# Products of ones in four idle stretches of TensorE at the head of an adaLN attention and FFN kernel

### Which function is being tuned?

```python
# x is 8 x 512 x 256, c is 8 x 256
mod = (silu(c) @ wmod).reshape(8, 6, 1, 256)          # sa, ca, ga, sb, cb, gb
h = layernorm(x) * (1 + ca) + sa
x = x + ga * attention(h, w_in, w_out)
h = layernorm(x) * (1 + cb) + sb
x = x + gb * ffn(h, w_gate_up, w_proj)
# attention: proj = h @ w_in.T, split in q, k, v, a, g; a gated recurrence over
# the tokens (chunks of 64), y = gate * (q * memory) + (1 - gate) * v, y @ w_out.T
# ffn: weights quantised to three values by groups of 64; silu(gate) * up, an rms norm, w_proj
```

### What was edited?

The loop over `WARM` becomes a helper that takes a bank and a count, and the helper is called four more times: with 6, 3, 8 and 3 products. Ahead of the last call TensorE now also waits for `proj_read` at `NM + 8`, as `gate_up(0, 0, 1)` right behind it does. Nothing reads these products; each bank is overwritten by a product with `start=True` or a transpose before it is read again.

```diff
--- before.py
+++ after.py
@@ -1249,8 +1249,12 @@
             for h in range(NC):
                 mm = pe.transpose(turn[0][:, h * B:(h + 1) * B], c_act[:, h * P:(h + 1) * P], ident[0:B, 0:B])
             mm.then_inc(cT_ps, 1)
-            for _ in range(WARM):
-                pe.matmul(ring[3][:, 0:P], ones[:, :], ones[:, :], start=True, stop=True)
+            def keep_busy(bank, count):
+
+                for _ in range(count):
+                    pe.matmul(bank[:, 0:P], ones[:, :], ones[:, :], start=True, stop=True)
+
+            keep_busy(ring[3], WARM)
             pe.wait_ge(cT_ok, 1)
 
             def modulation(n):
@@ -1462,8 +1466,10 @@
                 down(f, (2,), rest)
                 down(f, (3,))
 
+            keep_busy(ring[3], WARM // 2)
             ln_turn1(0)
             modulation(0)
+            keep_busy(ring[3], WARM // 4)
             for j in range(2):
                 turn_win(j)
             turn_modulation(0)
@@ -1505,6 +1511,7 @@
             mm.then_inc(wout_ps, 1)
             pe.wait_ge(qms_ok, 1)
             pe.wait_ge(mod_ok, 3)
+            keep_busy(rows[0], WARM // 2 + 2)
             mean_unit(2, rows)
             pe.wait_ge(h1_act, 2 * NC * 2)
             turn_unit(3, turn)
@@ -1555,6 +1562,8 @@
             pe.wait_ge(wbf_ok, 10)
             query_sums(1)
             pe.wait_ge(wbf_ok, 12)
+            pe.wait_ge(proj_read, NM + 8)
+            keep_busy(ring[2], WARM // 4)
             for m in range(NH):
                 if m == 1:
                     pe.wait_ge(wpk_ok, 3)
```

### What did one profiled run look like?

The page is one execution under the profiler, slowest core; times in us unless marked ns, Lnnn a source line. Parts: engine busy times, 40 slices in busy tenths (PEclk is TensorE's granted clock), DMA queues, the critical chain, the costliest instruction groups (busy, mean ns, idle before and its releaser), DMA issues.

```text
span 408.6 us, 6892 instructions
## 1 busy us (share of the span) xinstructions
PE 382.7 (94%) x2252; PEld 238.0 (58%) x2257; DVE 359.1 (88%) x748; ACT 286.3 (70%) x510; POOL 122.2 (30%) x192
## 2 busy tenths in 40 slices
PE   4879799988899999999999999999999999989995
PEld 4434555633746658555855486458645774548454
DVE  5499989897999699989998999989998998797886
ACT  3468795867486396979777886878697869650491
POOL 4041561062120152406060606060515140451300
PEclk9699899989999999999999999999999999999999
DMA  7993011000000000100010001000100010010001
GB/s 268 394 361 111 1 24 82 2 1 0 2 0 2 1 2 0 53 1 2 2 51 0 0 0 51 0 0 0 51 0 0 0 52 0 0 54 2 29 24 51
DMA packets 13589, 17.07 MB, mean 42 GB/s; under 512 B 488, under 2 KB 12288, under 8 KB 13312
## 3 DMA queue, kind: packets, MB, share of 16 engines
q1 hardware_dynamic: 13568, 16.80, 11.9%
HBM read 12.59 MB, written 4.21 MB: 41 GB/s over the span
## 4 chain that ended last, share of the span: by engine, by line
PE 78%; DVE 6%; ACT 6%; issue 6%; POOL 1%; DMA 1%; POOLq 0%; DVEq 0%; SPq 0%; ACTq 0%
PE ring L1307 25%; PE ring L1373 19%; PE rows L1400 12%; PE ring L1356 7%; PE turn L1287 4%; PE rows L1336 3%; PE ring L1380 2%; PE rows L1259 1%; PE turn L1346 1%; DVE wraw L929 1%; DVE hidden_all L936 1%; ACT xn L625 1%; PE turn L1395 1%; DMA x_all<-in_L_attn_x_dram 1%; ACT hidden_all L505 1%
## 5 line engine op out<-in xcount | busy, mean ns | idle before, releaser
L1373 PE MATMUL ring<-ffn_in,wguT 128*128 128x512 f16 x512 | 115.5, 382 | 3.3 <-DVE wraw L929 1.7
L1373 PEld LDWEIGHTS ring<-ffn_in,wguT 128*128 128x128 bf16 x512 | 49.9, 99 | 64.5 <-ACT wraw L600 4.0
L1307 PE MATMUL ring<-h_hi,win_hi 128*128 128x512 f16 x160 | 60.6, 379 | 1.5 <-ACT hidden_all L490 1.5
L1307 PE MATMUL ring<-h_hi,win_lo 128*128 128x512 f16 x160 | 60.6, 379 | 0.0
L1307 PE MATMUL ring<-h_lo,win_hi 128*128 128x512 f16 x160 | 60.6, 379 | 0.0
L600 ACT ACTIVATE wraw<-ring,now_f 128x512 f32<-128x512 f32 x64 | 43.9, 685 | 23.0 <-PE ring L1373 22.3
L929 DVE SCALAR_TENSOR_TENSOR wraw<-ring,now_f,wraw 128x512 f32<-128x512 f32 x64 | 47.7, 746 | 9.8 <-PE ring L1373 5.7
L1400 PE MATMUL rows<-wprojT,hidden_all 128*128 128x256 bf16 x480 | 55.2, 273 | 0.9 <-DVE hidden_all L936 0.9
L1400 PEld LDWEIGHTS rows<-wprojT,hidden_all 128*128 128x128 f16 x480 | 46.7, 98 | 7.8 <-DVE hidden_all L936 1.7
L936 DVE TENSOR_TENSOR hidden_all<-wraw,hidden_all 128x512 f16<-128x512 f32 x64 | 47.3, 740 | 1.2 <-ACT hidden_all L606 1.1
L606 ACT ACTIVATE hidden_all<-wraw 128x512 f16<-128x512 f32 x64 | 39.8, 622 | 2.1 <-DVE wraw L929 2.0
(11 more groups left out here) (224 smaller groups left out, 708.0 us busy)
## 6 DMA issues: line engine op xcount, KB each, us to landing
x_all<-in_L_attn_x_dram SPq DMA_DIRECT2D x8, 512.0 KB, 9.8
out_dram<-x_all SPq DMA_DIRECT2D x7, 512.0 KB, 3.0
wraw<-in_L_ffn_w_gate_up_dram SPq DMA_DIRECT2D x1, 2048.0 KB, 12.9
gates<-gate_rows_dram SPq DMA_DIRECT2D x2, 1024.0 KB, 4.7
ffn_in<-in_L_wmod_dram SPq DMA_DIRECT2D x3, 512.0 KB, 7.3
wraw<-in_L_ffn_w_proj_dram SPq DMA_DIRECT2D x1, 1024.0 KB, 9.2
recur<-in_L_attn_w_in_dram SPq DMA_DIRECT2D x1, 768.0 KB, 5.5
recur<-in_L_attn_w_in_dram SPq DMA_DIRECT2D x2, 256.0 KB, 5.7
```

The costliest lines, as they stand in the source:

```text
L1307: mm = pe.matmul(ring[n % 4][:, :], w, r[:, h, :], start=(k == 0), stop=(k == 5))
L1373: mm = pe.matmul(ring[2 * ((m + 1) % 2) + which][:, :], wguT[:, h, at:at + P], r[:, h, :], start=(k == 0), stop=(k == 3))
```

### What were the times without the change?

| | before |
|---|---|
| time, median of 3 runs | 411.25 us (410.05 to 411.48) |
| time of the profiled execution | 410.29 us |
| its span | 408.6 us |
| PE busy | 382.7 us (94%) |
| DVE busy | 359.1 us (88%) |
| ACT busy | 286.3 us (70%) |
| PE's share of the chain that ended last | 78% |
| mean granted clock of PE | 0.983 |

### What was predicted before the run?

The prediction took TensorE, where the change acts, to be short of clock and not of work. From 411.25 us it took 2.6 off, added 0.3 and took 0.3 off: 408.65, given as 408.6 us, range 406.5 to 410.8.

### What happened to the run time?

Run time stayed within half a per cent, down by 0.42%.

The kernel with the change took 408.21 us (median of 15 executions, 407.14 to 409.68), the kernel before 409.40 us over the same 15 rounds (408.73 to 411.48). The ratio is 0.9958, 95% interval 0.9942 to 0.9974: faster by 0.42%, which is 1.7 us of 409.4 by the ratio (1.1 to 2.4) and 1.2 us by the two medians. Timed again with other executions of the kernel before, the whole change gave 408.46 against 410.25 us, ratio 0.9950 (0.9928 to 0.9973). The two profiled executions lie further apart: 407.14 against 410.29 us. Why they overstate the gain is part of what follows.

What follows compares the result with a forecast made beforehand.

Steps and rivals of the forecast that it cites:

- The clock holds behind the first six products: At the head, six products inside TensorE's 3.18 us idle stretch leave 1.9 us idle and the granted clock stays up.
- Transposes 1.94 to 1.0 us, modulation product 3.58 to 1.9 us: At the head, the L1287 transposes and L1259 product run at full clock, taking 2.6 us off the path.
- 0.21 us for each product of ones: Cost of inserted products on TensorE: 1.3, 0.6, 1.7 and 0.6 us for the four calls.
- The second call hides behind ScalarE's copy: After the modulation product, three more products run while ScalarE copies; 0.6 us of work, no term in the sum.
- the third in the 2.22 us before L1430: Eight products, 1.7 us, fit into TensorE's idle stretch before L1430; no term in the sum.
- The fourth call costs 0.3 us: Before the gate and up products, three products delay these by 0.6 us, partly hidden by VectorE's scans: plus 0.3 us.
- Minus 0.3 us for other stretches of low clock: Elsewhere in the kernel, other half-clock stretches may shift, taken as minus 0.3 us.
- The sum from 411.25 us: Whole kernel: 411.25 - 2.6 + 0.3 - 0.3 = 408.65 us.
- Slower, at 413.9 us, if the clock fell all the same: Clock falls despite 1.9 us idle, later stretches too, so inserted products overrun: 413.9 us; slower by over 0.5% had 0.06.

### Why was the prediction right, and where it was off?

The main cause of the measured outcome: the six products of ones ahead of the first transposes break up the 3.18 us in which TensorE stood idle, and its clock no longer falls from 2.4 to 1.2 GHz (granted clock 1.00 to 0.50) over the first transposes and the modulation product. With this call alone the kernel took 408.81 and 408.72 us in two runs against 410.36 and 410.11 us before (ratios 0.9959 and 0.9964). With the other three calls and not this one it took 410.11 against 410.36 us, ratio 0.9990, no gain that can be measured. The whole change gives 0.9958 (0.9942 to 0.9974). None of 117 executions without the first call has a span below 406.8 us; 41 of 81 with it have.

The prediction said 408.6 us, 406.5 to 410.8; measured were 408.21 us. It gave 0.60 to "faster by over 0.5%" and 0.34 to "within 0.5%"; the measured 0.42% (0.26 to 0.58) is of the second kind. Point by point:

- *The clock holds behind the first six products, since 2.22 us of idle before L1430 did not cost it.* The outcome is right, the reason doesn't carry: with the third call alone 2.28 us of idle came before a fall, with three products in the first call 2.27 us did not, and with six only 0.4 to 1.1 us were left idle and not the 1.9 us that the prediction reckoned with. Every one of seven traces with a first call of 3, 6 or 12 products has the granted clock at 1.00 until 40 us, and each of four traces without it falls between 9.7 and 11.9 us. The Trainium skill, "TensorE: Matmul & The Clock Gate", section "What's actually happening", gives 1.2 GHz for a TensorE that has been idle and 2.4 GHz for a busy one; the traces agree, with the modulation product at 3.58 us in the low stretch and 1.88 us out of it.
- *Transposes 1.94 to 1.0 us, modulation product 3.58 to 1.9 us, together 2.6 us off the path.* Measured 1.09 and 1.88 us, and the first projection 2.60 us earlier in the traced pair. As the size of the gain over many executions this was too large (1.2 us by the two medians, 1.7 by the ratio, 1.9 by the mean spans of 117 executions without the first call and 81 with it), and it is the term that was mis-sized: the fall in the head was read from one trace as if each execution had it in full. It is as long as 9.7 to 16.5 us in two traces and only 10.3 to 13.7 and 11.8 to 15.2 us in two others, where it costs 1.6 and 1.8 us against 2.8. How often each kind comes was not traced.
- *0.21 us for each product of ones, so 1.3 us for the first six and 1.9 us left idle.* The products were sized nearly right, the idle rest was not: 0.65 us in the trace after. There the twelve records of the six products ran from 8.51 to 10.11 us, 1.60 us. The rest of the shift comes from the twelve products ahead of them. These ended at 7.64 us before (3.27 + 4.37), and after only all eighteen had ended at 10.11 us (3.23 + 6.88), since the products speed up at different moments: the windows show 7 records of them until 6 us and 9 at 6 to 7 us before, 6 or 7 until 8 us and 10 at 9 to 10 us after. It did not matter for the time, since the wait for ScalarE ends at the same 10.6 to 10.8 us, and three products held the clock as well, with 2.27 us left idle.
- *The second call hides behind ScalarE's copy, the third in the 2.22 us before L1430.* Right: the three products of the second call took 0.94 us, and the transposes behind them started at 14.83 us against 14.79 us without them; the eight of the third took 2.02 us and L1430 started at 47.47 us against 47.49 us.
- *The fourth call costs 0.3 us.* Wrong, it costs none: it delays the gate and up products by 0.8 us, but the next ones start at 84.01 us against 83.95 us without it, since they wait for VectorE, which is busy with its scans (2.38 us for two).
- *Minus 0.3 us for other stretches of low clock.* This was a guess that happened to have the right sign for the traced pair (0.6 us more than the head's 2.6). That the inserted calls earned it isn't shown: with six products alone one span was 405.3 us without such a stretch, the other 405.8 us with falls from 42 and 79 us. The 0.5 to 0.6 us belong to the fall near 42 to 44 us; the one near 80 us cost nothing in the pair of before and after. The costly one, near 103 us, was not in the trace of before at all: there TensorE stands idle for 1.67 us ahead of the products of squares, and a fall makes them 3.5 us long in place of 1.9 and the span 1.4 us longer (406.8 against 405.4 us, whole change).
- *The sum from 411.25 us.* That was the median of three executions; over 15 rounds the kernel before took 409.40 us. So it is in part luck that the predicted time lies 0.4 us from the measured one: the base was 1.85 us too high and the gain, put at 2.6 us, was 1.4 us too large against the 1.2 us between the medians, and the two errors offset each other.
- *Slower, at 413.9 us, if the clock fell all the same.* It didn't occur; no execution of the whole change took over 409.68 us.

Why the two profiled executions are 3.2 us apart and the medians 1.2 to 1.8 us: the traced execution after was the fastest of its 15 and had no fall anywhere. Others of the same kernel have spans up to 408.0 us with mean clocks down to 0.987, while the traced execution of before (410.29 us) was a usual one for that kernel.

What stays open, first: whether the kernel before escapes the fall in the head in some executions. 12 of its 93 executions whose clock was recorded beside experiments have a mean clock of 0.996 and spans of 406.8 to 407.1 us. A single fall from 101 us on gives 406.8 us by the trace of the whole change; a single short one in the head would give about 405.3 + 1.6 = 406.9 us. No such execution was traced. None of the 93 reached 0.999; of 27 with the whole change 6 did.

Second: whether the first call holds the clock in every execution. The slowest with 3, 6 or 12 products alone have spans of 408.5 to 408.8 us; the longest that was traced is 407.6 us, with falls from 41 and 102 us and none in the head.

Third: whether calls two to four move the later falls. In the three traces with all three of them no fall begins at 41 to 44 us, and in seven of the eight others one does. The times show no gain from it: the mean span is 406.6 us over 27 executions of the whole change and 406.7 us over 54 with the first call alone.

### What carries over to other kernels?

A filler product on an idle engine pays where two things meet: the clock falls because of that idle stretch, and the work behind it is on the path. Here one of four places had both. At the others the filler was free and gave nothing that could be measured: at the second it ran under ScalarE's copy, at the third within a wait for ScalarE, and at the fourth VectorE set the pace. When the gain hangs on the clock, one trace before and one after don't size it: compare the mean clock and the span of many executions, and price one fall by two traces that differ in that fall alone.

### What did the runs show of the hardware that was not expected?

- The same program has its falls of the clock at different places in different executions: the whole change none in one trace and one from 101 us in another, six products alone none in one and two from 42 and 79 us in another. In four traces without the first call, whose work on TensorE is the same up to the modulation product, the fall in the head begins at 9.7, 9.8, 10.3 or 11.8 us. The Trainium skill, "TensorE: Matmul & The Clock Gate", section "What's actually happening", says that the same kernel can have a different number of slow products at its start from run to run; the traces agree: with six products alone, windows of 1 us show 8 records of them at 8 to 9 us and 11 at 9 to 10 us in one trace, and 9 at 7 to 8 us and 12 at 8 to 9 us in the other.
- The length of the idle stretch just before alone doesn't tell whether the clock falls. With the third call alone, 2.28 us of idle ended at 10.83 us and the clock fell at 11.8 us. With three products in the first call, 2.27 us of idle ended at 10.70 us and it held. Ahead of the falls at 41 to 44 us TensorE was idle for only 1.07 or 1.08 us, and then made sixteen fp32 records of 8 columns (L1336); the clock fell during these or during the eight transposes behind them. The same 1.07 or 1.08 us stand there in the four traces in which it did not fall.
- At the start the granted clock of the windows is no guide: it reads 1.00 from 3 us on, in windows that see seven records of the ones products as well as in those that see ten or more (a record that two windows share counts in both). The counts of two traces, the kernel before and the one with three products, windows of TensorE:

```profile
5.00:6.00 1.00, 1.00 (x7) 1.00 1.08 360
6.00:7.00 1.00, 1.00 (x9) 1.00 0.98 318
```

```profile
6.00:7.00 1.00, 1.00 (x8) 1.00 0.97 296
7.00:8.00 1.00, 1.00 (x11) 1.00 1.09 377
```
